# GpSimd takes the second half of the product of probabilities and inverse sums in the last layer, first thing in its step

## What was changed

In the rotary steps' units GpSimd multiplies heads 8 to 15, as the first instruction of the following step, and VectorE multiplies heads 0 to 7 where it did before. TensorE's second bank of turned probabilities waits for GpSimd's semaphore. VectorE's reciprocal of a step waits for GpSimd's product of the unit before, since the inverse sums share one buffer. The tallies of semaphore counts follow.

```diff
-NORMED = Tally(lambda u: [(0,), (1,)] if attends(u) else [])
+NORMED = Tally(lambda u: ([(0,)] if by_head(u) else [(0,), (1,)]) if attends(u) else [])
+NORMED_REST = Tally(lambda u: [()] if by_head(u) else [])
...
-    before = [("norm", u - 1, 0), ("norm", u - 1, 1)] if by_head(u - 1) else []
+    before = [("norm", u - 1, 0)] if by_head(u - 1) else []
...
                 elif name == "P":
-                    pe.wait_ge(normed, NORMED.at(u - 1, j))
+                    if by_head(u - 1) and j == 1:
+                        pe.wait_ge(normed_rest, NORMED_REST.at(u - 1))
+                    else:
+                        pe.wait_ge(normed, NORMED.at(u - 1, j))
...
                 dve.wait_ge(dve_step, VSTEP.at(u, "sum"))
+                if by_head(u - 1):
+                    dve.wait_ge(normed_rest, NORMED_REST.at(u - 1))
                 V.reciprocal(inv[:, :], total[:, :]).then_inc(dve_step, 1)
...
+            def normalise_rest(u):
+                pool.wait_ge(dve_step, VSTEP.at(u, "recip" if split_heads(u) else "rinv"))
+                p = probs[:, u % 2, 8:16, :]
+                factor = inv if split_heads(u) else rinv
+                G.tensor_tensor(p, p, factor[:, 8:16, None].broadcast_to([128, 8, S]), ALU.mult).then_inc(normed_rest, 1)
+
             def step(u):
+                if by_head(u - 1):
+                    normalise_rest(u - 1)
                 if rotary(u):
                     rotate(u, range(2))
```

More of the change, by code:

```diff
@@ L314, in build @@
         normed = sem("normed")
+        normed_rest = sem("normed_rest")
         weighted = sem("weighted")
```

## What the kernel has to compute

```python
# last layer, per sequence; 16 heads, 64 queries, 64 keys
q, k = rope(x @ Wq) / 8, rope(ctx @ Wk)          # v = ctx @ Wv
scores = einsum('bhqd,bhkd->bhqk', q, k)
attn = softmax(where(mask, scores, -1e9), axis=-1)   # exp / sum: the product in question
out = einsum('bhqk,bhkd->bqhd', attn, v) @ Wo
y = layer_norm(x + out)
```

## Where the time went without the edit

| | |
|---|---|
| time before, median of 3 runs | 585.73 us (585.62 to 585.77) |
| profiled execution, its own time | 584.04 us |
| its span | 582.3 us |
| busy over the span: TensorE / VectorE / ScalarE / GpSimd | 526.4 / 446.9 / 342.0 / 302.2 us |
| mean granted clock of TensorE | 0.985 |
| 449.4 to 460.8 us (one odd rotary step): TensorE / VectorE / GpSimd busy | 10.71 / 10.70 / 8.25 of 11.40 us |
| 460.8 to 472.5 us (one even rotary step): TensorE / VectorE / GpSimd busy | 10.81 / 10.52 / 8.02 of 11.70 us |

### Profiler output for the unedited kernel

One profiled execution on the slowest core, in us unless ns is written; L12 is line 12 of the kernel. 1 busy time (PEld: TensorE's weight loads), 2 busy tenths in 40 slices (PEclk: granted clock), 3 DMA queues, 4 the chain that ended last, 5 costly groups with the idle time before them and its releaser, 6 DMA issues.

```text
span 582.3 us, 23604 instructions
## 1 busy us (share of the span) xinstructions
PE 526.4 (90%) x10336; PEld 476.6 (82%) x10336; DVE 446.9 (77%) x796; ACT 342.0 (59%) x873; POOL 302.2 (52%) x572
## 2 busy tenths in 40 slices
PE   7789999999998999999999997897878998999995
PEld 6578889999988889889898886887777887888885
DVE  4977977777777677777787888596849899898973
ACT  6366566757775675575645864454544565556553
POOL 2622634454453454263352648385646677667744
PEclk9989999999998999999999999899989999999999
DMA  8900000000111100000000000000000000000000
GB/s 254 303 3 3 3 1 3 2 3 2 40 38 37 30 13 2 2 3 2 3 2 3 2 2 3 2 3 2 7 2 8 12 8 7 8 12 8 7 13 15
DMA packets 10837, 12.73 MB, mean 22 GB/s; under 512 B 752, under 2 KB 8432, under 8 KB 10736
## 3 DMA queue, kind: packets, MB, share of 16 engines
q1 hardware_dynamic: 10736, 11.24, 6.4%
HBM read 10.18 MB, written 1.05 MB: 19 GB/s over the span
## 4 chain that ended last, share of the span: by engine, by line
PE 67%; DVE 17%; POOL 5%; ACT 5%; issue 5%; DMA 1%; SPq 0%; POOLq 0%; ACTq 0%; DVEq 0%
PE ps_p L581 13%; PE ps_p L429 9%; PE ps_p L431 7%; PE ps_p L430 7%; PE ps_p L553 6%; DVE probs L896 5%; PE ps_a L501 4%; PE ps_a L483 4%; POOL qT L1002 3%; DVE turn L787 3%; PE ps_a L465 3%; PE ps_p L546 2%; PE ps_p L606 2%; PE ps_p L548 2%; PE ps_p L547 2%
## 5 line engine op out<-in xcount | busy, mean ns | idle before, releaser
L1020 POOL TENSOR_TENSOR small<-mv,epsilon 128x1 f32<-128x1 f32 x48 | 18.1, 378 | 191.0 <-DVE mv L826 191.0
L581 PE MATMUL ps_p<-wo,headsT 128*128 128x128 f32 x768 | 96.0, 279 | 1.8 <-ACT headsT L650 1.3
L581 PEld LDWEIGHTS ps_p<-wo,headsT 128*128 128x128 f32 x768 | 93.1, 196 | 3.6 <-ACT headsT L650 1.4
L787 DVE TENSOR_TENSOR turn<-ps_p,rope 128x1024 f32<-128x1024 f32 x64 | 76.2, 1218 | 6.9 <-PE ps_p L431 3.9
L691 ACT ACTIVATE probs<-ps_a,top 128x64 f32<-128x64 f32 x256 | 56.4, 360 | 41.4 <-DVE top L855 41.4
L881 DVE TENSOR_REDUCE total<-probs 128x16 f32<-128x1024 f32 x48 | 58.2, 1212 | 23.4 <-ACT probs L701 20.7
L660 ACT ACTIVATE probsT<-ps_p 128x512 f32<-128x512 f32 x96 | 54.3, 612 | 35.3 <-PE ps_p L553 35.3
L678 ACT ACTIVATE headsT<-ps_a 128x512 f32<-128x512 f32 x60 | 32.6, 595 | 68.0 <-PE ps_a L501 68.0
L429 PE MATMUL ps_p<-xT_hi,wq_hi 128*128 128x256 f32 x192 | 60.9, 317 | 10.6 <-DVE turn L787 4.8
L553 PE MATMUL ps_p<-eye,probs 128*128 128x128 f32 x384 | 55.1, 275 | 12.8 <-DVE probs L896 6.3
L553 PEld LDWEIGHTS ps_p<-eye,probs 128*128 128x128 f32 x384 | 43.7, 141 | 23.2 <-issue 11.8
(11 more groups left out here) (139 smaller groups left out, 1400.2 us busy)
## 6 DMA issues: line engine op xcount, KB each, us to landing
out<-y_out SPq DMA_DIRECT2D x16, 64.0 KB, 1.5
X<-in_x SPq DMA_DIRECT2D x1, 768.0 KB, 8.4
across<-in_across SPq DMA_DIRECT2D x1, 704.0 KB, 10.6
wq_raw<-in_L_xattn_sa_wq SPq DMA_DIRECT2D x2, 256.0 KB, 3.1
wk_raw<-in_L_xattn_sa_wk SPq DMA_DIRECT2D x1, 512.0 KB, 4.9
wv_raw<-in_L_xattn_sa_wv SPq DMA_DIRECT2D x1, 512.0 KB, 7.2
wo<-in_L_xattn_sa_wo SPq DMA_DIRECT2D x1, 512.0 KB, 8.3
wo<-in_L_xattn_ca_wo SPq DMA_DIRECT2D x1, 512.0 KB, 9.5
```

The source lines that it names most:

```text
L581: last = mm(bank[:, 0:E], headsT[:, p, :, :].rearrange("r b q -> r (b q)"), wo[:, layer % 2, p, :], start=(p == 0), stop=(p == PAIRS - 1))
L787: ins = V.tensor_tensor(turn[:, j % 2, :, :].rearrange("d a (h b t) -> d a h b t", h=2, t=S), bank[:, None, :].broadcast_to([128, 2, 512]) ...
```

## Expected

The prediction took TensorE to bound the rotary steps, with VectorE close behind. Removed waits of 10 us less 2 us for pushed rotations made a gain of 8 us, so 577.7 us, with 572.5 to 584.0 as the range.

## On the chip

Run time went down by 2.9%.

The changed kernel takes 567.58 us (median of 4 runs, 566.39 to 568.34) where the kernel before takes 585.67 us beside it: a ratio of 0.9705, with a 95% interval of 0.9667 to 0.9744. That is 18.1 us faster, outside the range that was given and more than twice the gain that was forecast.

What follows compares the result with a forecast made beforehand.

Steps and rivals of the forecast that it cites:

- The direction: Whole kernel: faster with chance 0.86, within 0.2% with 0.06, slower with 0.08.
- the wait at the second bank: TensorE's wait before the second bank of turned probabilities, 0.63 us each in 13 records, 8.2 us in all, would go.
- Over 16 steps this makes 10 us: The removed wait at the second bank of turned probabilities, counted in all 16 steps, would gain 10 us.
- TensorE has only about 0.6 to 1.0 us of idle time per step: Rotary steps: this idle time limits the gain, so the whole 18 us that VectorE loses isn't gained.
- I take off 0.25 us in 8 odd steps, 2 us: GpSimd's 1.4 us product exceeds its 0.87 us wait in odd steps, pushing rotations by up to 0.5 us; costs 2 us.
- The rival to a slower kernel: Late GpSimd delays VectorE's third bank, 0.5 us in all 16 steps: 585.7 + 8, about 593 us; chance of slower 0.08.
- The size of what VectorE loses: VectorE loses one product of 1.15 us in each step, 18 us in all.

## Looking back

### Why the prediction was wrong in size

**What the change brought.** It made the kernel 18.1 us faster (585.67 to 567.58 us), where 8 us were forecast. In the profiled executions the gain was 17.8 us, and it has two main sources, about 9 and 7.5 us. The change acts in 16 steps. In 12 of the 13 without the feed-forward block the source is TensorE's wait for the second bank of turned probabilities, about 0.8 us a step and 9 us in all; with the change made in these 13 steps alone the kernel took 574.56 us, 0.9787 of the kernel before. In the three steps with the feed-forward block it is another wait: VectorE queued the low part of the block's turned input behind both products, and TensorE sat idle for it. With the change in these three steps alone the kernel took 581.93 us, 0.9897 of before. (By these two times the shares are 12.5 and 6.0 us, each uncertain by 2 to 3 us.) The remaining microsecond stands in the step ahead of the last feed-forward one, where TensorE's idle time in the middle of the score products fell from 1.53 to 0.48 us; the program has no wait there. In the traces such stops end 1.2 to 1.6 us after a transfer of instructions has landed (last section), and the change was not made for them, so this microsecond is luck.

**The direction, and the wait at the second bank: right.** The prediction read 0.63 us of waiting per step from the rows of TensorE's waits, and took the ones put down to ScalarE as the same wait. They went away with the others (from 7.7 us in 12 waits to none in the last layer's stretch). What it left out is that a stop between the two banks also makes TensorE start twice: four transposes took 0.60 us and the other four 0.63, where eight in one go take 1.04. From the first transpose to the last one 1.82 us passed before and 1.04 after, so the nine regular steps in which units 36 to 44 attend gained 0.78 us each, not 0.63.

**"Over 16 steps this makes 10 us": wrong.** There were 13 records, but not because records were missing: 12 steps have this wait, and the 13th record, 0.50 us ahead of both banks in the very last step, stayed after the change. In the three feed-forward steps TensorE runs both banks in one go of 1.04 us before and after. The prediction filled these up with the mean of the others, and didn't ask what the second product delays there.

**"TensorE has only about 0.6 to 1.0 us of idle time per step": the step that failed.** It is true of the two regular steps that were looked at. The feed-forward steps held one idle stretch each of 2.55, 2.44 and 3.05 us, all ended by the low part of the turned input (line 777); two of these are a row of the same table of waits from which the prediction took its 8.2 us (5.5 us in 2 waits, the longest 3.1). The change shortened the three together from 8.0 to 4.5 us, 3.5 us. That it is the place in the queue and not VectorE's load was shown by moving the second product behind that operation with everything left on VectorE: 579.60 us, 0.9855 of before, and steps of 17.40, 16.84 and 18.19 us where the change has 17.89, 16.83 and 17.35.

**The clock: not in the prediction.** Two of the three steps ran partly at the lower of TensorE's two levels, 1.2 instead of 2.4 GHz. Their granted clock was 0.92 and 0.84; from 0.4 to 0.8 us after the wait's end on, the feed-forward matmuls followed each other at 0.21 instead of 0.12 us, and the result matmuls took 2.95 and 2.70 us instead of 1.95. TensorE had just been idle for 2.55 and 3.05 us. A third such stretch, in the step at 0.84, began at 419.3 us, ahead of that step's long wait and 1.2 us behind the stop of 1.53 us in the score products. The Trainium skill, "TensorE: Matmul & The Clock Gate", section "What's actually happening", has the clock set by how busy TensorE has recently been; the rows agree in kind, though one idle stretch of 2.44 us was followed by no dip. The step without a dip gained 1.15 us, and its wait became 1.13 us shorter.

With 8 idle-filling matmuls in the wait of the kernel before, all three steps ran at 1.00 and lasted 55.9 us together instead of 59.6; the time fell to 581.52 us, 0.9948 of before. In that trace the stop of 1.53 us was gone as well, so the third stretch may have gone with the stop and not with the filled waits. So of the 7.5 us that the three steps gained in the traces, 3.5 are the wait, and the rest, 4.0, goes with the clock. About 1.3 us of the 4.0 belong to the third stretch and with it to the luck of the stop. This is an estimate: with the second product only moved, the last of the three steps had such a stretch ahead of its wait and none behind it, and took 0.84 us longer than after the change though its wait was 0.43 us shorter. The clock's part varies from one execution to the next. With only the 13 other steps changed, the first of the three kept its wait of 2.54 us and ran at 1.00; with 16 filling matmuls, which outlasted the wait, dips came up in other steps.

**"I take off 0.25 us in 8 odd steps, 2 us": wrong.** GpSimd's product was priced like a rotation, 1.4 us, and takes 1.04. The wait it was set against, 0.87 us, is a mean over 13 waits, of which most odd steps have two; ahead of the first rotation GpSimd waited 1.02 to 1.11 us in the regular odd steps. The product fills that wait to within some hundredths of a microsecond, and half of the 2.00 us of an even step, so the rotations begin as long after the maximum as before: 2.43 us in the odd step and 2.37 in the even one, in both traces. Without the product on any engine the kernel took 567.64 us, as with it, and the nine regular steps 96.81 us against 96.67. The rival to a slower kernel, a late GpSimd that delays the rotations, therefore found nothing to push (its price, 585.7 + 8, is 593.7 us and not 593).

**The size of what VectorE loses: too small, without consequence.** The mean of 1.15 us hid two lengths. In a regular even step the pair of products took 2.42 us and the one that is left takes 0.75, so 1.67 us went. It didn't matter, since TensorE's idle time is what could be had.

The sum in the traces, with the terms as they came out: 9.1 us in 12 steps, 3.5 us of waiting and 4.0 us that go with the clock in three, 1.05 us in the middle of the score products, 17.7 of 17.8 us.

### What to carry to other kernels

When an operation leaves a queue that is kept in order, list every consumer behind it in that queue, step type by step type: the wait that names the operation is only one of them, and the largest gain of a step can stand under the name of the instruction that was queued behind. Steps of a rarer kind are not filled up with the mean of the common ones; one timeline of each kind is worth more than two of the common one. In this kernel a stop of TensorE cost its wait, a second start (0.19 us between the two banks), and sometimes microseconds at the lower clock behind it.

### What the runs showed of the hardware

**One product, two prices.** VectorE's product of 128x512 took 732 to 1759 ns in the regular steps before, and 742 to 865 ns after. This is the line of the kernel before for 440 to 544 us, and the one after for the same steps (duration: least, median, longest):

```profile
L896 DVE TENSOR_TENSOR probs<-probs,inv x18: 732/1312/1759, 446.2 to 539.7; 128x512 f32<-128x512 f32 x18
```

```profile
L903 DVE TENSOR_TENSOR probs<-probs,inv x9: 742/749/865, 436.6 to 523.1; 128x512 f32<-128x512 f32 x9
```

Before, the first product of a pair took 0.73 to 0.87 us and the second 1.75 or 1.76. The second ran beside the fourth rotation on GpSimd for 1.2 us; that rotation took 1.70 to 1.73 us instead of 1.29, and it still does beside the one product that is left. The Trainium skill, "SBUF — State Buffer", section "Who interferes with whom", says that a VectorE instruction with two SBUF inputs contends with a GpSimd instruction that reads SBUF, and that one with at most one such input doesn't, outside the modes in which VectorE uses both of its ports. By this rule the place first in the step, beside instructions that read PSUM, is a good one for GpSimd's half. The traces agree with both: GpSimd's product at the head of the step runs beside the maximum and the rotary products, whose data come from PSUM, at 1.04 us, and the rotary products keep 1.22 us. The one time that it began beside VectorE's product, in the step behind the last rotary one, it took 1.49 us.

**An idle time that ends with a transfer of instructions.** TensorE stood still for 1.53 us within the score products just ahead of the last feed-forward step before, without any wait there, and for 0.48 us at the same place after, with 20 of 128 matmuls left in both. These are the lines of the waits, before and after:

```profile
PE ps_a L465 <- issue: 1.5, 1, 1.5
```

```profile
PE ps_a L467 <- issue: 0.5, 1, 0.5
```

With 16 idle-filling matmuls (32 passes) more in each of the three feed-forward steps it stood still for 1.77, 1.54 and 1.29 us within the score products of three other steps, with 15, 24 and 27 matmuls left, and ahead of the last feed-forward step that time was gone. The DMA records of the traces show what these stops have in common. Instructions arrive on queue 8 in transfers of 16 KB; one landed at 416.70 us before, and TensorE went on at 418.13. After the first 60 us the eight traces have 29 stops of over 0.3 us without a wait, and every one ended 1.23 to 1.60 us after such a landing. So TensorE seems to have waited for its instructions there; no run moved a transfer by itself, so the cause is not shown by experiment.
